# GpSimd's scatters of the last two groups' rows go out one behind each step's results

### Which function is being tuned?

```python
x = x + tanh(g_xattn[0]) * attention(layernorm(x), ctx, ctx, Wq, bq, ..., Wo, bo, mask)  # 16 heads, 120 keys
z = layernorm(x)                                # 4096 tokens x 128
scores = z @ gate_w + gate_b                    # 8 experts, the two best of each token
topk_vals, topk_idx = top_k(scores, 2)
p = softmax(topk_vals)
h = relu(einsum('td,edf->etf', z, w1) + b1)     # 512 hidden
y = einsum('etf,efd->etd', h, w2) + b2
x = x + tanh(g_ffn[0]) * sum_of_the_two(p, y)
```

### What does the change do?

The eight scatters of group 6, before in a row in round 34, go out one each behind the results of steps 5 to 12. The eight of group 7, before in a row at the start of round 37, go out one each behind the results of steps 17 to 24.

```diff
+BESIDE = {5 + n: (NG - 2, n) for n in range(2 * GB)}
+BESIDE.update({17 + n: (NG - 1, n) for n in range(2 * GB)})
...
+            def beside(i):
+
+                if i in BESIDE:
+                    F, n = BESIDE[i]
+                    scatter(F, n, 2 * GB)
+
...
                     elif k == B + 1:
                         rows(G - 1)
-                    elif k == B + 2:
-                        for n in range(2 * GB):
-                            half(G - 2, n)
-                    elif k == B + 5:
-                        for part in range(GB):
-                            scatter(G - 2, part, GB)
                 for j in PLAN.get(k - 1, []) + (PLAN[k] if k == NR - 1 else []):
                     if j % 2:
                         scatter_out(j // 2)
+                        beside(j // 2)
...
             for j in range(PLANNED, SUBS):
                 if j % 2:
                     scatter_out(j // 2)
+                    beside(j // 2)
```

### What does the profiler show before the change?

The page is one execution under the profiler, slowest core; times in us unless marked ns, Lnnn a source line. Parts: engine busy times, 40 slices in busy tenths (PEclk is TensorE's granted clock), DMA queues, the critical chain, the costliest instruction groups (busy, mean ns, idle before and its releaser), DMA issues.

```text
span 429.1 us, 12219 instructions
## 1 busy us (share of the span) xinstructions
PE 386.2 (90%) x4245; PEld 312.9 (73%) x4245; DVE 291.6 (68%) x1071; ACT 267.9 (62%) x828; POOL 260.0 (61%) x284
## 2 busy tenths in 40 slices
PE   3889999999999999999999999999969999999500
PEld 1457777777777768778776768999969999999500
DVE  4787887789788898888898976645742333333176
ACT  2567868778787878878787773444433445544254
POOL 5363446357789698798793545287777775544500
PEclk9999999999999999999999999999997999999955
DMA  3999999962000000000000185577729898885198
GB/s 83 233 290 411 412 411 390 225 92 57 28 20 16 21 20 14 29 15 20 28 16 20 35 264 197 155 229 217 219 67 322 253 292 270 274 290 169 37 312 277
DMA packets 47194, 72.20 MB, mean 168 GB/s; under 512 B 7973, under 2 KB 31661, under 8 KB 47133
## 3 DMA queue, kind: packets, MB, share of 16 engines
q1 hardware_dynamic: 42813, 62.44, 47.5%
q0 software_dynamic: 4320, 8.99, 5.9%
HBM read 41.94 MB, written 34.20 MB: 177 GB/s over the span
## 4 chain that ended last, share of the span: by engine, by line
PE 72%; DVE 9%; ACT 6%; DMA 4%; POOL 4%; issue 3%; SPq 1%; POOLq 0%; DVEq 0%; ACTq 0%
PE S L771 12%; PE S L651 7%; PE S L662 7%; PE T L753 6%; PE O L683 6%; PE U L753 6%; PE T L670 5%; PE U L670 5%; PE O L691 5%; ACT P L843 5%; DMA yg<-res 2%; PE E L643 2%; PE S L777 2%; POOL zs L997 2%; DVE nmax L1139 1%
## 5 line engine op out<-in xcount | busy, mean ns | idle before, releaser
L843 ACT ACTIVATE P<-S,nmax 128x120 f32<-128x120 f32 x512 | 137.1, 411 | 40.5 <-DVE nmax L1139 40.5
L997 POOL DMA_INDIRECT zs<-z,posu x64 | 64.4, 1007 | 46.0 <-PE O L691 25.3
L1008 POOL DMA_INDIRECT res<-yo,dpos x71 | 68.1, 960 | 36.4 <-DVE yo L1324 22.2
L1139 DVE TENSOR_REDUCE nmax<-S 128x4 f32<-128x480 f32 x128 | 75.1, 648 | 18.6 <-PE S L662 13.9
L771 PEld LDWEIGHTS S<-wbuf,H 128*128 128x128 f32 x568 | 74.6, 194 | 3.5 <-issue 0.2
L771 PE MATMUL S<-wbuf,H 128*128 128x128 f32 x568 | 75.6, 277 | 0.0
L651 PE MATMUL S<-mb_r,I_r 128*128 128x480 f32 x128 | 62.9, 493 | 4.7 <-ACT P L843 3.2
L887 ACT ACTIVATE H<-T,wbuf 128x256 f32<-128x256 f32 (+1 forms) x82 | 31.7, 445 | 43.2 <-PE T L753 42.1
L887 ACT ACTIVATE H<-U,wbuf 128x256 f32<-128x256 f32 (+1 forms) x78 | 30.5, 449 | 38.1 <-PE U L753 38.0
L958 POOL TENSOR_SCALAR z<-X,mv,rstd 128x128 f32<-128x128 f32 x60 | 47.3, 792 | 10.6 <-PE O L691 7.1
L970 POOL TENSOR_SCALAR Kb<-Kt,hm 128x480 f32<-128x480 f32 x28 | 41.4, 1487 | 13.3 <-PE O L726 6.6
(11 more groups left out here) (173 smaller groups left out, 636.4 us busy)
## 6 DMA issues: line engine op xcount, KB each, us to landing
wbuf<-wpk SPq DMA_DIRECT2D x40, 578.0 KB, 4.6
zs<-zero SPq DMA_DIRECT2D x1, 17952.0 KB, 59.7
yg<-res SPq DMA_DIRECT2D x16, 256.0 KB, 4.2
zin<-zs SPq DMA_DIRECT2D x31, 132.0 KB
wpk<-in_w SPq DMA_DIRECT2D x1, 2048.0 KB
wpk<-in_w SPq DMA_DIRECT2D x8, 256.0 KB
out<-X SPq DMA_DIRECT2D x16, 128.0 KB, 3.6
ctx_sb<-in_ctx SPq DMA_DIRECT2D x1, 1440.0 KB, 16.2
```

What stands on the lines that cost most here:

```text
L843: ins = nc.scalar.activation(P[:, n % 4, j, :], a[:, j * LK:(j + 1) * LK], ACT.Exp, bias=nmax[:, n % 4, j:j + 1])
L997: nc.gpsimd.indirect_dma_start(out=zs, out_offset=bass.IndirectOffsetOnAxis(ap=posu[:, F, k, i:i + 1], axis=0), in_=z2[:, F % 2, i, :], in ...
L1008: nc.gpsimd.indirect_dma_start(out=res, out_offset=bass.IndirectOffsetOnAxis(ap=dpos[:, n % NDP, h:h + 1], axis=0), in_=yo[:, n % NYO, h, ...
L1139: v.tensor_reduce(nmax[:, n % 4, :], Sb[n % NHG][:, 0:HG * LK].rearrange("p (j k) -> p j k", j=HG), AX_X, ALU.max, negate=True).then_inc(m ...
```

### What were the times without the change?

| | before |
|---|---|
| time, median of 3 (lowest to highest) | 430.16 us (429.28 to 431.97) |
| the profiled execution: time, span | 430.88 us, 429.1 us |
| TensorE (PE) busy | 386.2 us, 90% |
| VectorE (DVE) busy | 291.6 us, 68% |
| ScalarE (ACT) busy | 267.9 us, 62% |
| GpSimd (POOL) busy | 260.0 us, 61% |
| scatters to `zs` (L997) on GpSimd | 64, mean 1007 ns |
| scatters to `res` (L1008) on GpSimd | 71, mean 960 ns |

### Did it help?

Change in run time: +3.2%.

| | before | after |
|---|---|---|
| time, median (lowest to highest) | 429.58 us (427.99 to 431.97), 10 runs | 443.52 us (442.18 to 444.12), 9 runs |
| ratio, 95% interval | | 1.032 (1.0298 to 1.0342) |
| the profiled execution: time, span | 430.88 us, 429.1 us | 441.90 us, 440.1 us |

The kernel is 13.9 us slower by the medians. The two profiled executions lie 11.0 us apart, because the one of before took 1.3 us more and the one of after 1.6 us less than its median; what follows compares these two executions.

A forecast was written before the change was run, and what follows sets the result against it. TensorE was taken to wait for the last group's last scatter, set by GpSimd's issue rate. Eleven results ahead of it at 1.27 us add 13.9 us to 430.2, giving 444.1 us, range 440.5 to 447.

The forecast's parts named there:

- The bound: At the last table's first tile, TensorE may read rows only when every scatter of the last group has landed.
- The size: Results of steps 14 to 24 come ahead of the last scatter: 11 x 1.27 = 13.9 us later, near 329.1.
- That GpSimd would never wait for a result there: GpSimd stays behind TensorE through results of steps 14 to 24, so no new place costs idle time.
- the steps' own pace: TensorE takes 1.86 us a step, putting step 24 near 309, far ahead of GpSimd.
- the sum: Whole kernel: 430.2 + 13.9 = 444.1 us.
- The strongest way to the other side: GpSimd issues alternating operations faster than the row of eight, so the delay vanishes: about 430 us; within 1% given 0.04.
- Two terms: Around TensorE's stall: the last scatter's 3.54 us landing and the half-speed stretch afterwards, both carried over from before.
- The landing of the last scatter: From the last scatter's start to its rows having landed: 3.54 us before; TensorE was forecast to resume near 335.7.
- the half-speed stretch behind the stall: TensorE's granted clock of 0.65 from 322 to 330, already there before the change and counted unchanged.

### Why was the prediction right?

Predicted were 444.1 us, in 440.5 to 447; measured were 443.52 us, 13.9 us above the kernel before. The main cause of the loss: in the changed program eleven more scatters of finished results, those of steps 14 to 24, stand ahead of the last scatter of sorted rows. GpSimd works its program off in order, 1.27 us an operation, and is behind at that place. The last scatter therefore starts at 329.26 in place of 315.13 us, and TensorE, which may not read any tile of the last table before it has landed, stands still for 16.0 us in place of 3.3. Moving that one scatter alone, with the other 63 left where they were, took 442.7 us, against 429.3 for the kernel before on the same chip.

- The bound was named rightly: the loads of the last table hang on the last scatter of sorted rows. The queue that loads waited 25.8 us for it after the change and 13.2 before.
- The size was counted rightly: 11 operations of 1.27 us are 13.9 us, and the scatter started 14.1 us later, of which 0.2 us is that GpSimd's stretch began 0.2 us later. With three of the eleven results put behind the last scatter again the stall shrank by 3.8 us, three times 1.27.
- That GpSimd would never wait for a result there held: its first longer wait (0.79 us) came at 336.05, after TensorE had gone on. So the steps' own pace, 1.87 us, did not enter the sum.
- The alternation was assumed to be free, at the rate of the row of eight, and it was: with the scatters of group 6 alone alternated the kernel took 429.2 us, ratio 0.9983 with an interval of 0.9945 to 1.002. The strongest way to the other side, that alternating operations would be issued faster and the tables hold the load, is excluded by the same 1.26 us in both orders.
- Two terms were taken over unchanged, and in the profiled pair neither is. The landing of the last scatter took 2.27 us in place of 3.54, so TensorE went on 12.85 us later and not 13.9. And of the half-speed stretch behind the stall: before, the two steps from 321.80 to 328.55 took 6.75 us in place of 2 x 1.87, 3.0 us lost; after, only the step from 334.65 to 338.24 was slow, 3.59 us in place of 1.87, 1.7 us lost. So 1.3 us came back, and the last matmul ended 11.5 us later. The tail behind it, 27.2 us in place of 27.7, leaves the 11.0 us between the two profiled executions.
- Against the kernel that alternates the scatters of group 6 alone, where the last scatter keeps its early place, both terms nearly hold: there the landing took 2.28 us, TensorE went on at 321.07, and the two steps until 326.69 took 5.62 us, 1.9 us lost. The change puts TensorE 13.58 us later than that. So the 3.54 us of before were not due to group 7's scatters going out in a row of eight, as they do so there too; what they were due to stays open.
- That the medians differ by just the 13.9 us of the sum is in part luck: the profiled executions spread by 1.3 us in the landing, by 1.3 us in the half-speed work, and by 1.1 us in the tail behind the last matmul (27.2 to 28.3 us in all six). The predicted time also started from 430.16 us, a median of three runs, where ten runs gave 429.58.

The profile shows a scatter's instruction for 0.96 us, and its landing only in the chain. The Trainium skill, page "Perfetto Trace Analysis", section "DMA Instruction — SWDGE (GPSIMD)", says that the profiler ends such an instruction when its descriptors are written, not when the data has moved; the trace agrees, with 2.27 and 3.54 us from the start of the last scatter to its landing. The page "DMA: Bandwidth & Descriptors" of the Trainium skill, section "Anatomy of one DMA — SWDGE (gpsimd) path", gives about 2.0 us and the bytes at 436 GB/s for one such DMA; for 128 rows of 528 bytes (132 float32 values each) an estimate from it is 2.2 us. The landing after the change, 2.27 us, agrees; that before, 3.54 us, is longer than the page's figure.

### What carries over to other kernels?

Where one engine works off a queue in order and is behind, the place of the last operation that somebody waits for is a price: count the operations ahead of it, times their interval. Spreading work out "beside" other work moves the last piece furthest back, and one late piece costs as much as all of them when the consumer waits for the whole set (here 13.4 us for the one scatter moved alone, 13.9 for all sixteen). The advice that follows is to put what a stalled engine waits for ahead of what nobody waits for: here three results fewer ahead of the last scatter made the stall 3.8 us shorter, while the results themselves had a buffer of ten tiles, and no compute engine's wait in 280 to 400 us ended on their landing, before or after the change. A kernel with the last scatter further ahead than in the kernel before was not run.

### What did the runs show of the hardware?

The interval between two indirect scatters of 128 rows on GpSimd was 1.26 us whatever their order (0.96 us of instruction, 0.30 us between them), whether they went to one destination (eight in a row, 306.28 to 315.13) or to two in turn (from 311.57 to 329.26 after the change).

TensorE's clock fell to the lower of its two levels, 1.2 GHz, in the stalls of the kernels before and after, and came back only after work had been going again. Windows of the kernel before, then of the one after (columns as in the windows above):

```profile
318.50:320.00 1.50, 0.00 (x0) 0.00 (x0) 0.00 (x0) 0.00 (x0) 1.07 (x2) 1.00 0.13 44
320.00:321.80 1.80, 0.00 (x1) 0.01 (x1) 0.00 (x0) 0.00 (x0) 1.31 (x2) 0.71 0.60 130
...
326.00:327.00 1.00, 1.00 (x4) 0.73 (x4) 0.49 (x3) 0.00 (x0) 0.70 (x2) 0.50 1.04 357
327.00:328.00 1.00, 1.00 (x7) 0.91 (x6) 0.00 (x0) 0.36 (x1) 0.69 (x2) 0.70 1.03 404
328.00:329.00 1.00, 1.00 (x9) 0.95 (x9) 0.30 (x2) 0.48 (x2) 0.71 (x1) 1.00 1.00 360
```

```profile
324.00:330.00 6.00, 0.00 (x0) 0.00 (x0) 0.00 (x0) 0.00 (x0) 4.58 (x5) 0.50 0.16 55
...
336.00:337.00 1.00, 1.00 (x4) 0.82 (x4) 0.00 (x0) 0.14 (x1) 0.95 (x1) 0.50 0.99 374
337.00:338.00 1.00, 1.00 (x8) 1.00 (x7) 0.00 (x0) 0.70 (x2) 0.01 (x1) 0.61 1.00 292
338.00:339.00 1.00, 1.00 (x8) 0.92 (x7) 0.56 (x3) 0.00 (x0) 0.00 (x0) 1.00 0.92 285
```

The stall of 3.3 us was followed by the longer half-speed work (until within 327 to 328, from 321.80), the stall of 16.0 us by the shorter one (until within 337 to 338, from 334.65). A stall five times as long did not cost more clock: 3.0 us were lost to half speed before and 1.7 after, 2.5 behind the stall of 12.2 us of the kernel whose last scatters began three steps sooner, and 2.0 behind the stall of 16.0 us of the kernel with one scatter moved.

The clock can also fall behind a stall. With group 6 alone alternated the stall was 2.0 us and ended at 321.07; the clock was still full in 321 to 322, fell within 322 to 323 while TensorE was busy all the time, and was full again from 326:

```profile
321.00:322.00 1.00, 0.93 (x5) 0.85 (x6) 0.56 (x3) 0.00 (x0) 0.69 (x2) 1.00 0.72 180
322.00:323.00 1.00, 1.00 (x7) 0.97 (x6) 0.06 (x1) 0.68 (x2) 0.90 (x1) 0.57 1.00 392
...
326.00:327.00 1.00, 1.00 (x10) 0.97 (x9) 0.16 (x2) 0.67 (x2) 0.69 (x2) 1.00 1.02 258
```

The stall of 2.0 us, too, cost 1.9 us of half speed. All of these are single executions.
